# Residual additions of the attention output and the feed-forward as identity matmuls, copied out by ScalarE, with new engine orders

### Which function is being tuned?

```python
def _layer(x, wqkv, qs, ksc, wo, lg, lb, w1, b1, w2, b2):
    h = shift_token(x)
    q, k, v = jnp.split(h @ wqkv, 3, axis=-1)
    ...                                  # l2norm, rotary, attention in windows of 128
    x = x + o @ wo                       # attention residual
    h = shift_token(x)
    ...                                  # layer norm
    a, g = jnp.split(h @ w1 + b1, 2, axis=-1)
    h = a * jax.nn.gelu(g, approximate=False)
    x = x + h @ w2 + b2                  # feed-forward residual
    return x
for l in range(2):
    x = _layer(x, ...)                   # x starts as xn = layernorm(input)
out = input + mamba(xn) + x
```

### Which lines change?

`add_attention` and `add_feed` move from VectorE to ScalarE and become plain copies from PSUM to `X`. TensorE opens each accumulation with a matmul of the identity by `X`, so that the bank holds the sum. The waits for the earlier `X` move to TensorE. The five engines' lists are written anew throughout; of those only two stretches are shown.

```diff
 @block.vector
-            def add_attention(a):
-                l, w = divmod(a, NW)
-                dve.wait_ge(*filled(it, ("wo", a)))
-                if l:
-                    dve.wait_ge(*x2_ready.at(it, w // 2 + 1))
-                else:
-                    dve.wait_ge(*x0_ready.at(it, w + 1))
-                dve.tensor_tensor(X[:, w, :], bank(it, ("wo", a))[:, 0:D], X[:, w, :], ALU.add)\
-                   .then_inc(x1_ready.sem, 1)
-            def add_feed(f):
-                l, half = divmod(f, 2)
-                dve.wait_ge(*filled(it, ("w2", f)))
-                dve.wait_ge(*last_saved.at(it, f + 1))
-                dve.wait_ge(*filled(it, ("sh", f)))
-                dve.wait_ge(*hn_ready.at(it, 4 * f + 4))
-                dve.tensor_tensor(X[:, 2 * half:2 * half + 2, :],
-                                  bank(it, ("w2", f))[:, :].rearrange("p (w d) -> p w d", w=2),
-                                  X[:, 2 * half:2 * half + 2, :], ALU.add).then_inc(x2_ready.sem, 1)
 @block.scalar
+            def add_attention(a):
+                act.wait_ge(*filled(it, ("wo", a)))
+                act.activation(X[:, a % NW, :], bank(it, ("wo", a))[:, 0:D], ACT.Copy).then_inc(x1_ready.sem, 1)
+
+            def add_feed(f):
+                half = f % 2
+                act.wait_ge(*filled(it, ("w2", f)))
+                act.wait_ge(*last_saved.at(it, f + 1))
+                act.wait_ge(*filled(it, ("sh", f)))
+                act.wait_ge(*stats2_ready.at(it, 4 * f + 4))
+                act.wait_ge(*hn_ready.at(it, 4 * f + 4))
+                act.activation(X[:, 2 * half:2 * half + 2, :], bank(it, ("w2", f))[:, :].rearrange("p (w d) -> p w d", w=2),
+                               ACT.Copy).then_inc(x2_ready.sem, 1)
 @block.tensor
             def attention_out(a):
                 pe.wait_ge(*wo_loaded.at(it, D16 * (a // NW + 1)))
                 pe.wait_ge(*oT_ready.at(it, a + 1))
                 pe.wait_ge(*freed(it, ("wo", a)))
+                l, w = divmod(a, NW)
+                if l:
+                    pe.wait_ge(*x2_ready.at(it, w // 2 + 1))
+                else:
+                    pe.wait_ge(*x0_ready.at(it, w + 1))
+                pe.matmul(bank(it, ("wo", a))[:, 0:D], ident[:, :], X[:, w, :], start=True, stop=False)
                 for k in range(NJ):
                     m = pe.matmul(bank(it, ("wo", a))[:, 0:D], oT[:, k, :], wo[:, k, :],
-                                  start=(k == 0), stop=(k == NJ - 1))
+                                  start=False, stop=(k == NJ - 1))
 ...
             def feed_out(f):
                 pe.wait_ge(*w2_loaded.at(it, D16 * (f // 2 + 1)))
                 pe.wait_ge(*freed(it, ("w2", f)))
+                pe.wait_ge(*x1_ready.at(it, f // 2 * NW + f % 2 * 2 + 2))
                 for v in range(2):
+                    pe.matmul(bank(it, ("w2", f))[:, v * D:(v + 1) * D], ident[:, :], X[:, f % 2 * 2 + v, :],
+                              start=True, stop=False)
                     for i in range(NH):
 ...
-                                      w2[:, i + v if last else i, :], start=(i == 0), stop=(i == NH - 1))
+                                      w2[:, i + v if last else i, :], start=False, stop=(i == NH - 1))
 PE_ORDER
-heads(7) o(6,3) +q(0) s(7,0) s(7,1) +k(0) pT(7,0) wo(6) pT(7,1) pT(7,2) rb(7) pT(7,3) o(7,0) o(7,1) o(7,2)
+heads(7) +q(0) o(6,3) s(7,0) s(7,1) +k(0) pT(7,0) wo(6) pT(7,1) pT(7,2) o(7,0) pT(7,3) o(7,1) o(7,2) rb(7)
 DVE_ORDER
-+scan +scan +scan o(6) w2(2) m(7,0) m(7,1) +turn(q,0) m(7,2) m(7,3) +turn(k,0) rinv(7) +scan +scan o(7)
-+scan wo(6) wo(7) stats(3) +scan +scan +m(0,0) +m(0,1) +turn(q,1) +m(0,2) +m(0,3) +scan +scan gate(1)
++scan +scan +scan o(6) m(7,0) m(7,1) +turn(q,0) m(7,2) m(7,3) +turn(k,0) +scan rinv(7) +scan o(7) +scan
+stats(3) +scan +scan +m(0,0) +m(0,1) +turn(q,1) +m(0,2) +m(0,3) +scan gate(1) +scan h(3,0) h(3,1) +scan
```

More of the change, by code:

```diff
@@ L84 @@
[L84 to L87, removed]
+heads(7) +q(0) o(6,3) s(7,0) s(7,1) +k(0) pT(7,0) wo(6) pT(7,1) pT(7,2) o(7,0) pT(7,3) o(7,1) o(7,2) rb(7)
+o(7,3) wo(7) sh(3) +v(0) +heads(0) +q(1) +s(0,0) hT(3) +s(0,1) h(3,0) +dt(1) h(3,1) +k(1) h(3,2) h(3,3)
@@ new lines @@
+h(3,4) h(3,5) out(0) w2(3) +pT(0,0) +pT(0,1) +pT(0,2) +pT(0,3) +o(0,0) +rb(0) +o(0,1) out(1) +heads(1) +q(2)
++z(0) +k(2) +z(1) +z(2) +s(1,0) +o(0,2) +s(1,1) +v(1) +o(0,3) +pT(1,0) +pT(1,1) +pT(1,2) +z(3) +pT(1,3)
++v(2) +o(1,0) +o(1,1) +rb(1) +o(1,2) +o(1,3) +wo(0) +heads(2) +q(3) +wo(1) +s(2,0) +s(2,1) +sh(0) +k(3)
++pT(2,0) +pT(2,1) +pT(2,2) +pT(2,3) +v(3) +o(2,0) +o(2,1) +hT(0) +o(2,2) +o(2,3) +h(0,0) +h(0,1) +h(0,2)
++h(0,3) +h(0,4) +h(0,5) +rb(2) ++xnT(0) +heads(3) +w2(0) +s(3,0) +s(3,1) ++xnT(1) +wo(2) +x2T(0) +pT(3,0)
@@ new lines @@
+++in(0) +pT(3,1) +pT(3,2) +o(3,0) +pT(3,3) +q(4) +k(4) +o(3,1) ++in(1) +rb(3) +o(3,2) +o(3,3) ++in(2) +wo(3)
+++in(3) +sh(1) ++conv(0) ++conv(1) +heads(4) +q(5) +hT(1) +k(5) +h(1,0) +h(1,1) +h(1,2) +h(1,3) +h(1,4)
++h(1,5) ++xdbl +v(4) +s(4,0) +s(4,1) +w2(1) +pT(4,0) +pT(4,1) +heads(5) +x2T(1) ++dt(0) +pT(4,2) +pT(4,3)
++s(5,0) +q(6) +o(4,0) +o(4,1) +s(5,1) +k(6) +v(5) +o(4,2) +o(4,3) +rb(4) +pT(5,0) +pT(5,1) +pT(5,2) +pT(5,3)
++rb(5) +o(5,0) +o(5,1) +wo(4) +o(5,2) +o(5,3) +v(6) +wo(5) +sh(2) +heads(6) +q(7) +s(6,0) +k(7) +hT(2)
@@ L94 @@
[L94 to L98, removed]
@@ new lines @@
++turn(k,1) h(3,2) +rinv(0) h(3,3) +scan h(3,4) h(3,5) +scan +scan branch(0) +scan +scan +scan branch(1)
++scan +scan +scan +turn(q,2) +turn(k,2) +m(1,0) +m(1,1) +m(1,2) +m(1,3) +scan +scan +rinv(1) +o(0) ++norm(0)
++u(1) ++norm(1) +scan +scan +o(1) +scan +turn(q,3) +m(2,0) +m(2,1) +m(2,2) +m(2,3) +stats(0) +scan
++turn(k,3) +scan +scan +scan +h(0,0) +h(0,1) +scan +rinv(2) +h(0,2) +h(0,3) +scan +h(0,4) +h(0,5) +scan
++scan +scan +o(2) +m(3,0) +m(3,1) +m(3,2) +m(3,3) +scan +scan +rinv(3) +scan +scan +turn(q,4) +turn(k,4)
@@ new lines @@
++o(3) +scan +scan +stats(1) +scan +scan +scan +scan +turn(q,5) +turn(k,5) +scan +scan +h(1,0) +h(1,1)
++h(1,2) +h(1,3) +scan +h(1,4) +h(1,5) +scan +m(4,0) +m(4,1) +m(4,2) +m(4,3) +scan +scan +scan +scan +rinv(4)
++m(5,0) +m(5,1) +scan +turn(q,6) +m(5,2) +m(5,3) +turn(k,6) +scan +rinv(5) +o(4) ++u(0) +scan +scan +o(5)
++scan +scan +stats(2) +scan +m(6,0) +m(6,1) +turn(q,7) +turn(k,7) +m(6,2) +m(6,3) +scan +scan +scan +rinv(6)
++h(2,0) +h(2,1) +h(2,2) +h(2,3) +h(2,4) +h(2,5) +scan +scan +gate(0)
@@ L120 @@
-+pT(6,0) +dA +h(2,0) +h(2,1) +h(2,2) +h(2,3) +h(2,4) +h(2,5) +last(2) +pT(6,1) ++dA +rb(6) +turn(q,7)
-+turn(k,7) +pT(6,2) +pT(6,3) ++dA ++skip(0)
++dA heads(7) +dA +q(0) v(7) e(7,0) e(7,1) +k(0) pT(7,0) e(7,2) e(7,3) pT(7,1) pT(7,2) pT(7,3) rb(7) +dA +dA
+wo(6) +dA wo(7) +turn(q,0) +turn(k,0) +heads(0) hn(3) +v(0) +q(1) hT(3) +e(0,0) +e(0,1) +dA +dA +dA +e(0,2)
++e(0,3) +dA h(3,0) h(3,1) last(3) +dt(2) +dt(3) +k(1) h(3,2) h(3,3) h(3,4) h(3,5) +dA +dA +dA +dA +dA
++pT(0,0) w2(3) +pT(0,1) +turn(q,1) +turn(k,1) +pT(0,2) +pT(0,3) +dA +rb(0) +dA +dA +start(0) +dA +heads(1)
@@ new lines @@
++z(0) +q(2) +k(2) +z(1) +start(1) +z(2) +dA +dA +e(1,0) +e(1,1) +e(1,2) +e(1,3) +dA +pT(1,0) +pT(1,1) +dA
++v(1) +z(3) +pT(1,2) +pT(1,3) +turn(q,2) +turn(k,2) +rb(1) +v(2) +dA +q(3) +heads(2) +skip(1) +wo(0) +wo(1)
++dA +dA +e(2,0) +e(2,1) +e(2,2) +e(2,3) +k(3) ++xn(0) +pT(2,0) +pT(2,1) +hn(0) +pT(2,2) +pT(2,3) +hT(0)
++v(3) +dA +dA +dA +h(0,0) +h(0,1) +turn(q,3) +h(0,2) +h(0,3) +turn(k,3) +h(0,4) +h(0,5) +dA +rb(2) +dA
++heads(3) ++xnT(0) +dA ++xn(1) +dA +last(0) +w2(0) +dA +dA ++xnT(1) +e(3,0) +e(3,1) +e(3,2) +e(3,3) +pT(3,0)
@@ new lines @@
++x2T(0) +dA +wo(2) +pT(3,1) +pT(3,2) +q(4) +k(4) ++in(0) +pT(3,3) +dA +dA +rb(3) +dA +dA +wo(3) ++in(1)
+++in(2) ++in(3) +dA +dA +turn(q,4) +turn(k,4) +hn(1) ++silu(0) ++silu(1) +hT(1) +q(5) +heads(4) +last(1)
++k(5) +dA +dA +dA +h(1,0) +h(1,1) +h(1,2) +h(1,3) +h(1,4) +h(1,5) +dA +dA ++xdbl +v(4) +turn(q,5) +turn(k,5)
++dA +dA +e(4,0) +e(4,1) +e(4,2) +e(4,3) +w2(1) +dA +pT(4,0) +pT(4,1) +heads(5) +x2T(1) +dA ++dt(0) ++dt(1)
++pT(4,2) +q(6) +pT(4,3) +dA +k(6) +e(5,0) +e(5,1) +e(5,2) +e(5,3) +v(5) +rb(4) +pT(5,0) +pT(5,1) +dA +dA
@@ L122 @@
++pT(5,2) +pT(5,3) +rb(5) +dA +dA +dA +wo(4) +turn(q,6) +turn(k,6) +wo(5) +v(6) +heads(6) +dA +dA +q(7)
++hn(2) +k(7) +hT(2) +e(6,0) +e(6,1) +dA +last(2) +dA +e(6,2) +e(6,3) ++skip(0) +pT(6,0) +dA +dA +h(2,0)
++h(2,1) +h(2,2) +h(2,3) +h(2,4) +h(2,5) +rb(6) +turn(q,7) +turn(k,7) ++dA ++dA +pT(6,1) +pT(6,2) +w2(2)
++pT(6,3)
 """
 POOL_ORDER = """
-add(30) scan +scan add(31) +turn(q,0) +rot(q,0) +rot(k,0) +add(0) merge(1) +turn(k,0) +q(1) +add(1) +scan
-stats(3) +skip(0) +scan +rot(q,1) +scan +add(2) +add(3) +scan +rot(k,1) +turn(q,1) +turn(k,1) +scan +add(4)
@@ L131 @@
-+scan +scan +scan +add(23) +add(24) +add(25) +scan +rot(q,6) +rot(k,6) +scan +turn(q,6) +scan +q(7)
-+turn(k,6) +add(26) +add(27) +stats(2) +turn(q,7) +turn(k,7) +rot(q,7) +scan +rot(k,7) +add(28) +add(29)
-+scan +scan +carry2 ++q(0)
+add(30) scan +scan add(31) +rot(q,0) +turn(q,0) +rot(k,0) merge(1) +turn(k,0) +add(0) +add(1) +scan stats(3)
```

(107 more changed lines are left out.)

159 lines of the change are left out of this document (45 added, 114 removed).

### What did one profiled run look like?

The page is one execution under the profiler, slowest core; times in us unless marked ns, Lnnn a source line. Parts: engine busy times, 40 slices in busy tenths (PEclk is TensorE's granted clock), DMA queues, the critical chain, the costliest instruction groups (busy, mean ns, idle before and its releaser), DMA issues. The chain is left out here.

```text
span 2176.2 us, 39560 instructions
## 1 busy us (share of the span) xinstructions
PE 1946.1 (89%) x11840; PEld 1318.8 (61%) x11840; DVE 1905.0 (88%) x2598; ACT 1648.1 (76%) x4031; POOL 1044.2 (48%) x1214
## 2 busy tenths in 40 slices
...
GB/s 184 171 207 200 185 206 225 180 174 228 197 220 184 198 228 202 170 209 237 184 210 156 207 226 195 229 177 179 213 218 231 172 181 213 195 201 180 224 166 54
DMA packets 131842, 425.22 MB, mean 195 GB/s; under 512 B 13584, under 2 KB 34832, under 8 KB 113072
## 3 DMA queue, kind: packets, MB, share of 16 engines
...
## 5 line engine op out<-in xcount | busy, mean ns | idle before, releaser
L762 DVE TENSOR_TENSOR_SCAN hb<-dA,state,hb 128x512 f32<-128x512 f32 x512 | 659.3, 1288 | 31.1 <-ACT dA L956 15.0
L1178 POOL DMA_DIRECT2D ysum<-dA x256 | 220.0, 873 | 394.7 <-DVE dA L769 295.2
L755 DVE TENSOR_TENSOR hb<-u_sb,bc 128x1024 f32<-128x1024 f32 x256 | 324.1, 1266 | 68.3 <-DMA bc<-bc_rows 62.0
L956 ACT ACTIVATE dA<-dt_sb,par 128x512 f32<-128x512 f32 x512 | 348.1, 726 | 33.9 <-DMA ysum<-dA 32.7
L1162 POOL COPY state<-hb 128x2 f32<-128x2 f32 x256 | 200.2, 784 | 334.2 <-DVE hb L762 333.6
L769 DVE TENSOR_TENSOR dA<-hb,bc 128x1024 f32<-128x1024 f32 x256 | 313.4, 1224 | 0.0
L1487 PE MATMUL ring<-hT,w 128*128 128x256 f32 x1280 | 299.4, 389 | 8.4 <-ACT hT L1104 8.4
L1058 ACT ACTIVATE rot<-rot,rnorm 128x64 f32<-128x64 f32 x1024 | 255.1, 336 | 54.4 <-DMA rot<-sq 39.2
L1487 PEld LDWEIGHTS ring<-hT,w 128*128 128x128 f32 x1280 | 243.4, 194 | 59.2 <-ACT hT L1104 20.7
L1083 ACT ACTIVATE probs<-ring,nmax 128x256 f32<-128x256 f32 x512 | 235.5, 479 | 54.3 <-DVE nmax L841 53.9
L1247 POOL TENSOR_TENSOR rnorm<-rnorm,powers 128x8 f32<-128x8 f32 x128 | 244.3, 1908 | 23.5 <-POOL rnorm L1244 21.1
...
## 6 DMA issues: line engine op xcount, KB each, us to landing
bc<-bc_rows SPq DMA_DIRECT2D x128, 1024.0 KB, 6.2
ysum<-dA POOLq DMA_DIRECT2D x256, 512.0 KB, 7.1
rot<-sq POOLq DMA_DIRECT2D x128, 256.0 KB, 4.7
...
```

Source lines behind the costliest of these rows:

```text
L755: dve.tensor_tensor(hb[:, slot:slot + 2, :], u_pair, bc[:, g % 2, :, 0, :], ALU.mult)\
L762: dve.tensor_tensor_scan(hb[:, k % H_RING, :], dA[:, k % DA_RING, :], hb[:, k % H_RING, :], state[:, k:k + 1], ALU.mult, ALU.add).then_inc ...
L956: act.activation(dA[:, k % DA_RING, :], dt_sb[:, j, :], ACT.Exp, scale=par[:, C_ALOG + n:C_ALOG + n + 1]).then_inc(dA_ready.sem, 1)
L1178: pool.dma_start(ysum[j, :, :], dA[:, out:out + 2, :].rearrange("p n t -> p (n t)"), accum_op=ALU.bypass if first else ALU.add).then_inc(a ...
```

### What were the times without the change?

| | |
|---|---|
| median of 3 runs | 2177.48 us (2172.27 to 2177.95) |
| the profiled execution: its time / its span | 2178.02 us / 2176.2 us |
| TensorE busy (matmul) | 1946.1 us, 89% |
| VectorE busy | 1905.0 us, 88% |
| ScalarE busy | 1648.1 us, 76% |
| GpSimd busy | 1044.2 us, 48% |
| mean granted TensorE clock | 0.962 of full speed |

### Faster or slower?

New time over old: 0.9696, so faster.

The kernel after takes 2109.95 us (median of 4, 2104.59 to 2112.29) beside 2175.73 us (median of 4) of the kernel before on the same chip: ratio 0.9696, 95% interval 0.9672 to 0.9719.

A forecast was written before the change was run, and what follows sets the result against it. The prediction took waits crossing between TensorE and VectorE, no single engine, to bound the kernel. Half of 42.3 us plus 40 us, 61 us, against 48.5 us left 12 us net: 2177 - 12 = 2165 us, range 2120 to 2208 us.

The forecast's parts named there:

- Nothing alone bounds the kernel; the waits that cross between engines do: Mid-run stretches of 267 us: TensorE about 92% busy, VectorE 91%, ScalarE 79%; waits crossing between the first two set the pace.
- VectorE loses 48.5 us: Residual additions leave VectorE: 26.7 us for 64 attention ones and 21.8 us for 32 feed-forward ones.
- TensorE gains 48.5 us: 128 identity matmuls of 256 columns on TensorE, at 379 ns each: 48.5 us, or 6.1 us per stretch.
- ScalarE gets copies of 49.3 us: 64 copies of 128x256 and 32 of 128x512 on ScalarE, 30.1 + 19.1 us, into over 50 us idle per stretch.
- ScalarE will release the attention residual no sooner: TensorE idles only 9.8 and 18.3 us until the attention residual; ScalarE's copy would not shorten that.
- Half of the 42.3 us that TensorE waits for the reciprocal comes back, because VectorE is relieved: TensorE idles 42.3 us ahead of the spread matmuls until VectorE's reciprocal; half was supposed to go.
- The new orders find another 40 us: The rewritten engine lists were supposed to recover another 40 us among waits of both TensorE and VectorE.
- 61 us come back against 48.5 us of new TensorE work, 12 us net: Whole kernel: 61 us of recovered waits less 48.5 us of identity matmuls, 12 us net, giving 2165 us.
- The other side: TensorE paces the kernel, 2200 to 2230 us: TensorE's added work costs 53 us, 2230 us, or some 2200 with orders' help; slower by over 0.3%: chance 0.35.

### Why was the prediction wrong?

The main cause of the measured 66 us is a stall of SyncE's list that the new lists removed, and not the move of the two residual additions to ScalarE. In each of the six steady passes the sixth broadcast load of B and C rows stood behind loads that had to wait for ScalarE. It went out 5.2 to 5.7 us late and took 12.2 to 15.6 us to land, where it takes 4.7 to 5.9 in the kernel after. VectorE stood still for 5 to 8 us in each pass, and TensorE behind it. Moving that one load ahead, in the kernel before and with nothing else changed, took 2178.28 to 2141.24 us (37 us, ratio 0.9833); putting it back in the kernel after cost 33 us. The new lists as a whole, with the additions left on VectorE, gave 46.5 us; the move gave about 20 us on top. The 10 us or so that the lists give beyond that one load were not traced to a cause.

- *Nothing alone bounds the kernel; the waits that cross between engines do.* Right, and more so than the prediction used it. With the 128 identity matmuls left out TensorE is busy 50.1 us less and the kernel is only 14 to 22 us faster.
- *VectorE loses 48.5 us.* Somewhat less: its busy time is 39.8 us lower (1906.2 to 1866.4) between the new lists with the additions on VectorE and the kernel after. The rows of the additions sum to 26.5 + 21.9 = 48.4 us there; why the total falls by less stays open.
- *TensorE gains 48.5 us.* Leaving the identity matmuls out takes 50.1 us of its busy time, so the size is right, but by luck. The price came from a row of 64 records at 379 ns, and an f32 matmul shows as two records: that row is of 32 matmuls (4 in each of the 8 chunks) and 19.0 us. Read so, 128 matmuls would be 128 x 19.0 / 32 = 76 us, near the 42.2 + 39.5 = 81.7 us of their own rows. That the total rises by less than the rows made up for the misreading.
- *ScalarE gets copies of 49.3 us.* Mis-sized a little: 24.5 + 19.2 = 43.7 us, since the 128x256 copy takes 397 ns and not 471.
- *ScalarE will release the attention residual no sooner.* Right against the kernel before: TensorE waits 11.9 us for the copy, where it waited 9.8 us for the addition.
- *Half of the 42.3 us that TensorE waits for the reciprocal comes back, because VectorE is relieved.* Size and reason both missed. All but 1.8 us came back, and relief of VectorE was not needed for it: with SyncE's one load moved and all additions still on VectorE the wait was 6.8 us, and with the new lists and all additions on VectorE it was 2.1 us. The prediction stopped at the engine that ended TensorE's wait and did not ask what VectorE itself had waited for; the same view had the answer, VectorE until the DMA of the broadcast rows, 62.0 us with a longest wait of 8.3 us, beside 8.2 us for the reciprocal.
- *The new orders find another 40 us.* This was a guess without a row, and near: the lists alone gave 46.5 us, but these hold the 42.3 us too. The prediction said that it couldn't price the reordering; its largest part could be priced, from that wait and from where the sixth broadcast load stands in the old and the new SyncE list of the diff.
- *61 us come back against 48.5 us of new TensorE work, 12 us net.* This is the step that failed, and more by its charge than by its gain. It charged the identity matmuls in full to the time, on an engine that does not set it alone; they cost 14 to 22 us. With the charge at that size the sum is 2130 to 2138 us. The rest is the gain: 66 us net and 14 to 22 us of cost make 80 to 88 us that came back, where the prediction had 61, and it looked for them in VectorE's load and not in SyncE's list.
- *The other side: TensorE paces the kernel, 2200 to 2230 us.* Not borne out for the lists of the change. Under the old lists the move alone took 2250 us, and there the waits point at late copies: with the broadcast load early as well, at 2217 us, the shift matmuls waited 49.0 us for ScalarE's copy where they had waited 9.8 us for VectorE's addition. So at the places tried the move needs lists made for it. That it is worth 20 us under the new lists and costs 72 us under the old ones was measured with places for the additions and copies that were picked by hand, and how much of either number is those places stays open.
